# Tile 0 of the gated attention made inside the latent attention's last step, and the experts' last pairs in another order

**Trace summary.** One profiled execution on the slowest core, in us unless ns is written; L12 is line 12 of the kernel. 1 busy time (PEld: TensorE's weight loads), 2 busy tenths in 40 slices (PEclk: granted clock), 3 DMA queues, 4 the chain that ended last, 5 costly groups with the idle time before them and its releaser, 6 DMA issues.

```text
span 363.3 us, 6328 instructions; the slowest of 8 cores (354.2 to 363.3 us)
## 1 busy us (share of the span) xinstructions
PE 287.6 (79%) x2112; PEld 205.6 (57%) x2119; DVE 246.3 (68%) x668; ACT 211.8 (58%) x531; POOL 92.5 (25%) x142
## 2 busy tenths in 40 slices
PE   1898999999968799978766789798688865848744
PEld 0786677667646667625464567576457643324333
DVE  2347788888894447759588998558213993596983
ACT  2138876578751145457172679858624841578981
POOL 1102022221111010121154454323005650541110
PEclk9999999999997999989898999699678899898998
DMA  7997016542052599330141046510000000000000
GB/s 197 327 276 141 7 33 146 125 102 78 5 161 72 178 298 254 124 115 1 29 139 29 1 147 185 188 63 3 0 0 3 14 14 7 1 0 0 2 14 15
DMA packets 21283, 31.74 MB, mean 87 GB/s; under 512 B 13506, under 2 KB 14980, under 8 KB 19204
## 3 DMA queue, kind: packets, MB, share of 16 engines
q1 hardware_dynamic: 21252, 31.35, 31.0%
HBM read 30.52 MB, written 0.26 MB: 85 GB/s over the span
## 4 chain that ended last, share of the span: by engine, by line
PE 38%; DVE 25%; ACT 13%; issue 9%; SPq 6%; POOL 5%; DMA 3%; DVEq 0%; ACTq 0%; POOLq 0%
SPq L2175 5%; PE ps L784 3%; PE ps L2895 3%; PE ps L317 2%; PE ps L2041 2%; ACT a_pr L520 2%; PE ps L870 2%; PE ps L815 2%; DMA a_rope<-in_a_rope 2%; DVE d_qs L1862 2%; PE ps L834 2%; DVE a_nm L639 2%; PE ps L2032 2%; PE ps L2019 2%; ACT g_abs L252 2%
## 5 line engine op out<-in xcount | busy, mean ns | idle before, releaser
L520 ACT ACTIVATE a_pr<-ps,a_nm 128x257 f32<-128x257 f32 x64 | 29.9, 479 | 13.9 <-DVE a_nm L639 13.9
L252 ACT ACTIVATE g_abs<-g_ring 128x1024 bf16<-128x1024 f32 x30 | 31.4, 1053 | 0.0
L1797 ACT ACTIVATE d_pr<-d_st,d_nm 128x257 f32<-128x257 f32 x32 | 16.0, 503 | 14.6 <-DVE d_nm L1896 14.6
L2019 PE MATMUL ps<-d_kc,d_qc 128*128 128x257 f32 x64 | 19.6, 432 | 5.8 <-POOL d_qc L1708 5.6
L2895 PE MATMUL ps<-f_wt,f_nxT 128*128 128x512 bf16 x61 | 18.2, 433 | 6.9 <-DVE f_act L2785 4.5
L159 POOL TENSOR_TENSOR rstd_all<-std_all,neg_half 128x2 f32<-128x2 f32 x6 | 4.3, 713 | 69.7 <-DVE std_all L150 69.7
L639 DVE TENSOR_REDUCE a_nm<-ps 128x2 f32<-128x514 f32 x32 | 21.9, 683 | 0.0
L834 PE MATMUL ps<-ident,a_pr 128*128 128x128 f32 x128 | 20.5, 286 | 0.6 <-DVE a_pT L647 0.6
L455 POOL TENSOR_TENSOR a_sf<-a_sf,a_ratio 128x256 f32<-128x256 f32 x8 | 4.9, 615 | 63.1 <-DVE a_ratio L668 63.1
L647 DVE COPY a_pT<-ps 128x512 f32<-128x512 f32 x24 | 16.4, 686 | 5.7 <-PE ps L834 5.7
L291 DVE TENSOR_SCALAR g_int<-g_ring,f_ws 128x1024 int16<-128x1024 f32 x24 | 18.3, 782 | 0.0
(11 more groups left out here) (363 smaller groups left out, 805.4 us busy)
## 6 DMA issues: line engine op xcount, KB each, us to landing
g_ring<-in_g_w SPq DMA_DIRECT2D x15, 1024.0 KB, 6.9
a_cT<-in_ctx SPq DMA_DIRECT2D x8, 257.0 KB, 3.5
d_cT<-in_ctx SPq DMA_DIRECT2D x8, 257.0 KB, 5.3
d_wo<-in_d_wo SPq DMA_DIRECT2D x1, 2048.0 KB, 12.0
a_wqk<-in_a_wqk SPq DMA_DIRECT2D x2, 512.0 KB, 6.7
d_wuq<-in_d_wuq SPq DMA_DIRECT2D x1, 768.0 KB, 4.8
b_wqk<-in_b_wqk SPq DMA_DIRECT2D x1, 512.0 KB
c_g<-in_c_g SPq DMA_DIRECT2D x1, 512.0 KB, 18.4
```

The source lines that it names most:

```text
L252: act.activation(g_abs[:, k, :], g_ring[:, g % SLOTS, k, :], ACT.Abs, accum_out=g_asum[:, 2 * g + k:2 * g + k + 1]).then_inc(g_abs_sum.sem, 1)
L520: ins = act.activation(pr[j][:, g, :], ps[:, S_BANK[u % 2] + k, S:LK], ACT.Exp, bias=nm[j][:, g:g + 1], accum_out=ssum[j][:, 0, g:g + 1])
L2019: ins = pe.matmul(ps[:, S_BANK[u] + k, 0:LC], lhsT=qc[s // BT][:, g, s % BT, :, :].rearrange("p h q -> p (h q)"), rhs=kc[j][:, :], start=T ...
```

**Timings so far.**

- time, median of 3 runs: 366.55 us (363.65 to 377.53)
- profiled execution: 365.12 us, span of its slowest core 363.3 us
- spans of the 8 cores: 354.2 to 363.3 us, mean granted clock 0.929 to 0.961
- busy share of the span: PE 79%, DVE 68%, ACT 58%, POOL 25%
- chain that ended last: PE 38%, DVE 25%, ACT 13%, issue 9%, SPq 6%, POOL 5%
- largest line of that chain: SPq L2175 (block transfers of the gated attention), 5%

**Task.**

```python
x = x + _L1_xattn_ref(_layernorm(x), ctx_2048, itok, ...)   # latent attention, 16 heads, 257 keys
x = x + _L1_attn_ref(_layernorm(x), ...)                    # gated attention:
    q, k, v = proj(Wq, bq), proj(Wk, bk), proj(Wv, bv)      # 16 heads of 16, 32 tokens
    scores = q @ k^T / sqrt(hd)
    truth_penalty = sigmoid(truth_gate) * norm(k) * 0.01
    logp = log_softmax(scores); entropy = -sum(exp(logp) * logp)
    scores = scores - truth_penalty + entropy, position, mean and smoothness terms
    out = softmax(scores) @ v;  return out @ Wo.T + bo
x = x + _L1_ffn_ref(_layernorm(x), ...)                     # 8 experts, top 2, ternary weights
```

**Patch.** In the latent attention's last two steps and its tail every engine gets a part of the gated attention's tile 0: its variance, reciprocal root and normalisation, the turn, the projections of values, keys and queries, their evictions, the 16 block transfers, the squared keys and both halves of the scores. Buffers that this needs lie in a free region; tile 0 uses other banks than tile 1. The gated attention itself begins with the evicted scores of tile 0 and with tile 1's normalisation. In the experts' last tile the last pair's down product goes to bank 2 and no longer waits for the addition before it, the down product of pair 1 stands before the turn of pair 2, and the rounding clamp behind the addition.

```diff
             last_shares(B - 1)
+            early["blocks"](eng)
...
             steps(step)
+            early["pool"](eng)
...
                     if not (b == 0):
                         turn_out(b - 1, u, first)
+                    if u == 0 and b == B - 1:
+                        early["turned"](act, 0)
                 scale(b, j, 0)
                 if b + 2 in D_MEANS:
...
             scale(B - 1, 1, 1)
+            early["values"](act, 0)
             output_out(B - 2, 6, NT - 1)
-            for u in range(2):
-                turn_out(B - 1, u)
+            turn_out(B - 1, 0)
+            early["keys_out"](act, 0)
+            turn_out(B - 1, 1)
+            early["queries_out"](act, 0)
             output_out(B - 1, 7, NT - 1)
...
                     recip(b - 1, 1 - j, 1)
+                if n == B - 1:
+                    early["normal"](dve)
                 pieces = round_pieces(dve, D_ROUNDS[b]) if b in D_ROUNDS else None
...
+                    early["variance"](dve)
             keys_out(0, 0, True)
...
                     turn(b - 1, 1 - j, 0)
+                if n == B - 1:
+                    early["turn_x"](pe, 0)
...
+                if n == B - 1:
+                    early["project_v"](pe, 0)
...
             weigh(B - 2, 0, 1)
             turn(B - 1, 1, 0)
+            pe.wait_ge(masked.sem, masked.at(B, 0))
+            early["project"](pe, 0, 1)
             weigh(B - 1, 1, 0)
             turn(B - 1, 1, 1)
+            early["project"](pe, 0, 0)
             weigh(B - 1, 1, 1)
             project(NT - 1, 1, B)
+            early["score"](pe, 0, 0)
+            early["score"](pe, 0, 1)
         return dict(sp=sp, pool=pool, scalar=scalar, vector=vector, tensor=tensor)
...
+        X_BANKS, Q_BANKS, V_PLACES = (Y_BANK, X_BANK), (S_BANK, PT_BANK), ((Y_BANK, HID), (V_BANK, 0))
...
+        def blocks(eng, t):
+            eng.wait_ge(v_ready.sem, v_ready.at(t, 1))
+            for h in range(HA):
+                for b in range(BT):
+                    eng.dma_start(vb[t][tokens(h), b, h, :],
+                                  vs[t][tokens(b), h, :, :].rearrange("p g e -> p (g e)")).then_inc(vb_loaded[t].sem, 16)
+        def first_blocks(eng):
+            eng.wait_ge(zeroed_first.sem, zeroed_first.at(1, 0))
+            blocks(eng, 0)
         def sp(eng):
             eng.wait_ge(zeroed.sem, zeroed.at(1, 0))
-            for t in range(NT):
-                eng.wait_ge(v_ready.sem, v_ready.at(t, 1))
-                if t > 1:
-                    eng.wait_ge(o_psum.sem, o_psum.at(t - 1, 0))
-                for h in range(HA):
-                    for b in range(BT):
-                        eng.dma_start(vb[t % 2][tokens(h), b, h, :],
-                                      vs[t % 2][tokens(b), h, :, :].rearrange("p g e -> p (g e)")).then_inc(vb_loaded[t % 2].sem, 16)
+            blocks(eng, 1)
+        def first_pool(eng):
+            eng.memset(vs[0][:, :, :, :], 1.0).then_inc(zeroed_first.sem, 1)
+            eng.memset(vb[0][:, :, :, :], 0.0).then_inc(zeroed_first.sem, 1)
+            eng.wait_ge(var_first.sem, var_first.at(0, 1))
+            eng.tensor_tensor(rstd_all[:, 0:1], std_all[:, 0:1], neg_half[:, 0:1], ALU.pow).then_inc(rstd_first.sem, 1)
+            keys(eng, 0)
+        def keys(eng, t):
+            eng.wait_ge(qk_ready.sem, qk_ready.at(t, 3 * KT))
+            eng.wait_ge(kn_psum.sem, kn_psum.at(t, 0))
+            eng.tensor_tensor(kk[:, :, :, :], kx[:, :, :, :], kx[:, :, :, :], ALU.mult).then_inc(kk_ready.sem, 1)
...
         def pool(eng):
-            norm_pool(eng, n)
+            eng.wait_ge(var_ready.sem, var_ready.at(n, 1))
+            eng.tensor_tensor(rstd_all[:, 1:2], std_all[:, 1:2], neg_half[:, 1:2], ALU.pow).then_inc(rstd_ready.sem, 1)
             eng.wait_ge(xn_ready.sem, xn_ready.at(NT, 0))
-            for j in range(2):
-                eng.memset(vs[j][:, :, :, :], 1.0).then_inc(zeroed.sem, 1)
-                eng.memset(vb[j][:, :, :, :], 0.0).then_inc(zeroed.sem, 1)
+            eng.memset(vs[1][:, :, :, :], 1.0).then_inc(zeroed.sem, 1)
...
+        def turned(act, t):
+            act.wait_ge(xT_psum.sem, xT_psum.at(t, 1))
+            act.activation(xnT[:, :, :], ps[:, X_BANKS[t], 0:HID].rearrange("p (k c) -> p k c", k=KT), ACT.Copy)\
+                .then_inc(xT_ready.sem, 1)
+        def keys_out(act, t):
+            act.wait_ge(qk_psum.sem, qk_psum.at(t, 1))
+            if t == 0:
+                act.wait_ge(bias_ready.sem, bias_ready.at(1, 0))
+            for m in range(KT):
+                for o in range(2):
+                    act.activation(kx[:, m, o, :], ps[:, QK_BANK, m * P:m * P + P], ACT.Identity,
+                                   bias=bk[:, m, o:o + 1], scale=odd[:, o:o + 1]).then_inc(qk_ready.sem, 1)
+        def queries_out(act, t):
+            act.wait_ge(qk_psum.sem, qk_psum.at(t, 2))
+            for m in range(KT):
+                act.activation(q[:, m, :], ps[:, Q_BANKS[t], m * P:m * P + P], ACT.Identity, bias=bq[:, m:m + 1],
+                               scale=1.0 / np.sqrt(D)).then_inc(qk_ready.sem, 1)
+        def values(act, t):
+            bank, at = V_PLACES[t]
+            act.wait_ge(v_psum.sem, v_psum.at(t, 1))
+            if t == 0:
+                act.wait_ge(zeroed_first.sem, zeroed_first.at(1, 0))
+            else:
+                act.wait_ge(zeroed.sem, zeroed.at(1, 0))
+            act.activation(vs[t][:, :, :, 0:D], ps[:, bank, at:at + HID].rearrange("p (h g e) -> p h g e", h=BT, g=HA),
+                           ACT.Copy).then_inc(v_ready.sem, 1)
...
         def scalar(act):
             act.wait_ge(w_loaded.sem, w_loaded.at(1, 0))
             act.activation(sg[:, :], gates[:, :], ACT.Sigmoid).then_inc(sig_done.sem, 1)
-            act.wait_ge(bias_ready.sem, bias_ready.at(1, 0))
...
-            def values(t, j, pair=0):
-                act.wait_ge(v_psum.sem, v_psum.at(t, 1))
-                act.wait_ge(zeroed.sem, zeroed.at(1, 0))
-                if pair is not None:
-                    act.wait_ge(vb_loaded[j].sem, vb_loaded[j].at(pair, 0))
-                act.activation(vs[j][:, :, :, 0:D], ps[:, V_BANK, 0:HID].rearrange("p (h g e) -> p h g e", h=BT, g=HA),
...
-            turned(0)
-            queries_keys(0)
-            values(0, 0, None)
-            turned(1)
             scores(0, True)
+            turned(act, 1)
...
-        def vector(dve):
+        def first_variance(dve):
             dve.wait_ge(w_loaded.sem, w_loaded.at(1, 0))
             dve.tensor_scalar(bq[:, :], bqk[:, 0:KT], 1.0 / np.sqrt(D), None, ALU.mult).then_inc(bias_ready.sem, 1)
             dve.tensor_tensor(bk[:, :, :], spread(bqk[:, KT:], 2, 2), spread(odd[:, :], 1, KT), ALU.mult)\
                 .then_inc(bias_ready.sem, 1)
-            norm_vector(dve, n)
+            layer_wait(dve, n, 1)
+            dve.bn_aggr(mv_all[:, 0, :], st_all[:, 0, :]).then_inc(aggr_ready.sem, 1)
+            dve.wait_ge(aggr_ready.sem, aggr_ready.at(n, 1))
+            dve.tensor_scalar(std_all[:, 0:1], mv_all[:, 0, 1:2], EPS_LN, None, ALU.add).then_inc(var_first.sem, 1)
+        def first_normal(dve):
+            dve.wait_ge(rstd_first.sem, rstd_first.at(0, 1))
+            normed(dve, xn[:, :], 0).then_inc(xn_ready.sem, 1)
+        def vector(dve):
+            dve.bn_aggr(mv_all[:, 1, :], st_all[:, 1, :]).then_inc(aggr_ready.sem, 1)
+            dve.wait_ge(aggr_ready.sem, aggr_ready.at(n + 1, 0))
+            dve.tensor_scalar(std_all[:, 1:2], mv_all[:, 1, 1:2], EPS_LN, None, ALU.add).then_inc(var_ready.sem, 1)
+            dve.wait_ge(rstd_ready.sem, rstd_ready.at(n, 1))
+            dve.wait_ge(xT_psum.sem, xT_psum.at(1, 0))
+            normed(dve, xn[:, :], 1).then_inc(xn_ready.sem, 1)
             dve.wait_ge(sig_done.sem, sig_done.at(0, 1))
-            def normal(t, first=False):
...
+        def turn_x(pe, t):
+            pe.wait_ge(xn_ready.sem, xn_ready.at(t, 1))
+            for k in range(KT):
+                ins = pe.transpose(ps[:, X_BANKS[t], k * P:k * P + P], xn[:, k * P:k * P + P], ident[:, :])
+            ins.then_inc(xT_psum.sem, 1)
+        def project(pe, t, w):
+            bank = QK_BANK if w == 1 else Q_BANKS[t]
+            pe.wait_ge(xT_ready.sem, xT_ready.at(t, 1))
+            for m in range(KT):
+                for k in range(KT):
+                    ins = pe.matmul(ps[:, bank, m * P:m * P + P], lhsT=wqk[:, w, k, m * P:m * P + P],
+                                    rhs=xnT[:, k, :], start=(k == 0), stop=(k == KT - 1))
+            ins.then_inc(qk_psum.sem, 1)
+        def project_v(pe, t):
+            bank, at = V_PLACES[t]
+            pe.wait_ge(xT_ready.sem, xT_ready.at(t, 1))
+            if t > 0:
+                pe.wait_ge(sc_ready.sem, sc_ready.at(t, 0))
+                pe.wait_ge(kn_out.sem, kn_out.at(t, 0))
+            for k in range(KT):
+                ins = pe.matmul(ps[:, bank, at:at + HID], lhsT=xnT[:, k, :], rhs=wv[:, k, :],
```

(110 more changed lines are left out.)

**Effect.** Change in run time: -2.6%.

The changed kernel takes 355.38 us (355.18 to 355.90, 4 runs), against 366.26 us of the kernel before beside it; the ratio is 0.9742, 95% interval 0.9705 to 0.9780. In two later comparisons the kernel before stood at 364.67 and 364.37 us, so the gain is nearer to 9.4 us (0.0258 of 364.5) than to the 10.9 us of the two medians. One of the four runs of the kernel before, 377.53 us, was slow, and the ratio compares fast runs only. The prediction was 358.3 us.

A forecast was written before the change was run, and what follows sets the result against it. Bounds: the latent attention's TensorE tail at low clock, then 10.4 us of VectorE preparation before the gated attention's first reduction. Gains 6.0 + 2.2 + 0.1 = 8.3 us, from 366.55 to 358.3 us, range 354.5 to 362.5.

The forecast's parts named there:

- The first reduction of scores: Start of the gated attention: VectorE's first reduction at about 275.2 us instead of 280.65, 5.4 us earlier, after a shorter preparation.
- Another 0.6 us: Gated attention, weighing of tile 1: its block transfers land near 294 us, before the shares (about 296.4), saving 0.6 us.
- The transfers as such: Gated attention's 32 block transfers, one run of 21.87 us: half move into the tail, the other 16 take about 11 us.
- The tail of the latent attention: Latent attention's end: added work costs about 2.3 us at low clock, or ends 3 us earlier; 0.1 us gain taken.
- The experts' order: Experts' last tile: own bank for the last pair and earlier product of pair 1 remove about one round, 2.2 us.
- The removed round: Experts' last tile: one product and addition on the chain, costing 1.24 + 1.03 us.
- The rival: Tail 5 us longer, VectorE stalled for GpSimd's root, start only 4 us earlier: about 366 us; no separate chance given.

**Why the prediction was right, and which of its terms were mis-sized.**

The main cause is the early start of tile 0. With everything of the change but that early work (idle gaps of the tail filled with unread products, experts in the new order) the kernel took 359.71 us, ratio to before 0.9883 (0.9847 to 0.9919); with it 355.38 us, ratio 0.9742. So by the ratios 5.1 us of about 9.4 are the early work, about 3.1 us the clock in the tail (filling alone: 362.14 us, ratio 0.9914), and about 1.1 us the experts' order; by the medians (364.37, 362.14, 359.71 and 355.38 us) they are 4.3, 2.2 and 2.4 us. The early work is the largest either way. The intervals are about 1.4 us wide to either side, so the last two terms lean on the traces.

- **The first reduction of scores, forecast 5.4 us sooner after the tail's last addition: right.** On the core that was read (core 0, the slowest before) it came 6.03 us sooner (10.40 to 4.37 us), in the mean of 8 cores 5.48. The limit was named rightly: VectorE's own preparation. The scores of tile 0 are ready 2.7 us before VectorE takes them up. Not all of it is work taken away, which the prediction did not see: on the three cores that had the full clock this stretch had taken 8.97 us, on the five others 10.3 to 10.4 us at a granted 0.83 or 0.84. So 4.6 us come off at full clock; the rest, 1.4 us on the core that was read, goes with the lower clock under which TensorE had made what VectorE waited for.
- **Another 0.6 us because the weighing of tile 1 stops waiting for its block transfers: wrong.** The wait went, the time did not. It had been there on three of the eight cores only, 0.56 to 0.75 us; on the other five the weighing waited 0.25 us for ScalarE's eviction of the turned shares. From the first reduction to that weighing the same core took 21.72 us before and 21.78 us after, because the shares of tile 1 were themselves turned later: their four transposes took 1.03 us in place of 0.66 us, with the granted clock at 0.50 for most of that time in place of 1.00. A wait of 0.75 us with another of 0.25 us behind it is worth at most 0.5 us, and here that was given back.
- **The transfers as such.** Their issue filled 21.4% of the chain that ended last, from 270 us on. With all 32 put back into one run, 21.64 us long, and the rest of the change kept, the kernel took 355.08 us. Before, they ran beside the long VectorE chain and ended last by 0.5 us; a chain followed back through the last arrival names them and hides the other path.
- **The tail of the latent attention, forecast as 0.1 us of gain: the term mis-sized.** The prediction had both cases, 2.3 us longer at the low clock and 3 us shorter at the full one, and put the sum nearly between them. It was the second: from the last scaling to the addition 12.21 to 9.27 us on that core, 10.45 to 9.26 us in the mean, with the granted clock 1.00 on all 8 cores where five had fallen. On the core that was read the clock fell from 1.00 to 0.50 at 257.4 us and stayed there to 267.7; just before, TensorE had waited 0.71, 0.18 and 0.71 us for ScalarE between groups of 0.66 us. The Trainium skill, page "TensorE: Matmul & The Clock Gate", section "A second HAM failure mode: psum-queue depth-cycling", describes a matmul kernel (bf16, 512 columns) in which frequent short idle times between groups of matmuls make the clock oscillate between half and full. This trace agrees in that no wait in the tail before was longer than 0.98 us and the clock still fell on five cores; but three cores that waited as often and as long stayed at 1.00, and what decides between them is not shown. Filling the waits with products that nobody reads brought the tail to 8.99 us at clock 1.00 on every core, so it is the filled time and not the earlier results that did this. The same tail at full clock with nothing in its waits had taken 8.85 us (three cores before), so the early work costs 0.4 us there and the clock gives back up to 3.4. The gain is larger in the measured time than in the mean of cores, since the time is that of the slowest core, and the three slowest cores before were the three with the longest tails.
- **The experts' order, forecast as 2.2 us: mis-sized, 1.1 to 1.2 us in this kernel.** The removed round was worth what was forecast only at the higher clock. From VectorE's last product to the first of the last two additions the old order takes 10.03 us on that core, the new one 9.49 us at a granted clock of 0.64, and 8.05 us on a core that had 0.79. With the old order put back alone, this stretch takes 10.47 us in the mean against 9.35; but where unread products filled the tail, twice as many as needed, and nothing started early, the new order took 2.1 us off it (10.67 to 8.60) and four of eight cores came to 8.06 or 8.07. The two down products that now stand back to back took 3.62 us at the low clock, 1.04 and 1.05 us at the higher one. The prediction took 1.03 us from a row at full clock. In the trace the product of the last pair but one, whose input is ready at 345.06 us, also stands behind the turn of the last pair until 346.01. The whole times can't settle the size: they give 1.1 to 3.1 us, by the pair of kernels and by ratio or median.
- **The rival** (the tail 5 us longer, VectorE stalled in the last step for GpSimd's root) did not come: VectorE was idle 0.70 us there, and the scaling that begins the tail came 0.3 us later in the mean (255.63 us before, 255.91 us after), less than kernels without any early work differ among themselves (255.36 to 256.32 us).

The time fell inside the range and 2.9 us under the forecast. On the core that was read the terms came out at 6.03, -0.06, 2.94 and 0.54 us, 9.45 in all, against the forecast 5.4, 0.6, 0.1 and 2.2, 8.3 in all: 3.5 us too little in two terms, 2.3 us too much in the two others. That they nearly cancel is luck. The remaining 1.8 us is about what lies in the point that was counted from, 366.55 us, a median of three runs, where the kernel before later stood at 364.4 to 364.7 us.

**What to carry to other kernels.**

When one phase ends in TensorE work that waits on evictions and the next begins with preparation, put the next phase's first tile into the waits: it removes the preparation and, apart from that, can hold the clock, which here was worth 2 to 3 us and was to be had even with products nobody reads. Price a matmul in a reordered stretch at both clock levels, and read each core's granted clock there, since the slowest core sets the time and one core's trace need not be like the others'. Before crediting the removal of a wait, look for the input that arrives just before it, and on how many cores the wait is there at all.

**What the runs showed that was not expected.**

- The same tail ran at different clocks on different cores of one execution: before, 8.85 to 12.21 us from the last scaling to the addition, three cores at 1.00 throughout and the rest below it; in the seven profiles with a filled tail (8 cores each) all 56 tails were at 1.00.
- A product call with f32 operands of 128 columns shows as two matmuls in the trace (8 calls, 16 records, 1.95 us). Counting records of the changed kernel as calls doubled the filling in two experiments. The tail grew by 2.55 us (8.99 to 11.54), on five of eight cores the stretch behind it took 11.5 to 11.8 us in place of 8.98, and a gain (ratio 0.9914) became a loss (1.0028).
- The experts' end ran at a lower clock after the change: 0.62 to 0.64 granted on all 8 cores, where seven of eight had 0.83 before. Why is not shown.
